# Self attention: the next batch's norm transposed and modulated in steps 7 to 10, in place of x, and split in steps 15 to 17

## What was changed

TURN_AT moves from steps 14 to 17 to steps 7 to 10, and the statistics and the norm move ahead of it. ScalarE's modulation writes back into x, in the 128 columns that the transposes have read, and no longer into a tile of its own. The rounding to the high part, also on ScalarE, leaves the modulation's step and stands in steps 15 (two), 16 (two), behind the exps; VectorE's subtraction stands in 16 (two), 17 (two), behind the masks. The dense halves of the next batch begin with value 0 at step 17 in place of qk 0 at step 19. Steps 23 and 26 lose their halves. Three splits of q and k stand closer to their rotation. The next x is loaded after the last subtraction. Weights come in the order value, q, k.

```diff
@@ -1020,20 +1020,20 @@
 ROT = [(d + HD // 2) % HD for d in range(HD)]
 
 
-DENSE = [("norm", n) for n in range(KC)] + [("qk", 0), ("qk", 1), ("value", 0), ("value", 1), ("qk", 2), ("qk", 3),
-                                            ("value", 2), ("value", 3)] + [("qk", n) for n in range(4, 8)]
+DENSE = [("value", 0), ("qk", 0), ("qk", 1), ("value", 1), ("qk", 2), ("qk", 3), ("value", 2), ("value", 3)] + [("qk", n) for n in range(4, 8)]
 
 DENSE_NOW = {0: [("value", 2, 0)], 1: [("value", 2, 1)], 2: [("value", 3, 0), ("value", 3, 1)],
              3: [("qk", 4, 0)], 4: [("qk", 4, 1)], 5: [("qk", 5, 0)], 6: [("qk", 5, 1)],
              11: [("qk", 6, 0)], 12: [("qk", 6, 1)], 13: [("qk", 7, 0)], 14: [("qk", 7, 1)]}
-DENSE_NEXT = {19: [("qk", 0, 0)], 20: [("qk", 0, 1)], 21: [("qk", 1, 0)], 22: [("qk", 1, 1)],
-              23: [("value", 0, 0)], 24: [("value", 0, 1)], 25: [("value", 1, 0)], 26: [("value", 1, 1)],
+DENSE_NEXT = {17: [("value", 0, 0)], 18: [("value", 0, 1)], 19: [("qk", 0, 0)], 20: [("qk", 0, 1)],
+              21: [("qk", 1, 0)], 22: [("qk", 1, 1)], 24: [("value", 1, 0)], 25: [("value", 1, 1)],
               27: [("qk", 2, 0)], 28: [("qk", 2, 1)], 29: [("qk", 3, 0)], 30: [("qk", 3, 1)]}
 OUT_AT = 4
-STATS_AT, APPLY_AT = (4, 6), (11, 12)
-TURN_AT = (14, 15, 16, 17)
-SPLIT_NOW = {0: 2, 1: 3, 8: 4, 9: 5, 16: 6, 17: 7}
-SPLIT_NEXT = {24: 0, 25: 1}
+STATS_AT, APPLY_AT = (2, 4), (5, 6)
+TURN_AT = (7, 8, 9, 10)
+HIGH_AT, LOW_AT = (15, 15, 16, 16), (16, 16, 17, 17)
+SPLIT_NOW = {0: 2, 1: 3, 8: 4, 9: 5, 14: 6, 16: 7}
+SPLIT_NEXT = {22: 0, 24: 1}
 ATT_LAG = LAG + HG
 
 
@@ -1059,8 +1059,8 @@
         nm = PhaseNorm(k.norm, B)
         gate_in, res_in = count("gate_in", 1, 16), count("res_in", 1, 16)
         stored = count("stored", TT, 16, base=0)
-        dense_mm = count("dense_mm", 16)
-        act_dense = count("act_dense", 8)
+        dense_mm, value_out = count("dense_mm", 12), count("value_out", KC)
+        norm_mm, norm_full = count("norm_mm", KC), count("norm_full", KC)
         cos_done, shuffled = count("cos_done", 8), count("shuffled", 8)
         sin_done, roped = count("sin_done", 8), count("roped", 8)
         qk_high, qk_low = count("qk_high", 8), count("qk_low", 8)
...
@@ -1088,16 +1087,23 @@
         probs = sb("probs", [P, PR, S])
         probs_t = sb("probs_t", [P, HG, KC, S // 2])
         att = sb("att", [P, NG, S])
-        gate, gated = sb("gate", [P, D]), full
+        gate, gated = sb("gate", [P, D]), sb("gated", [P, 2, D])
         mask_u8 = gated[:, 0, :].bitcast(U8).rearrange("p (t n) -> p t n", t=TT)
         dense, score_ps, turn_ps = [ps(f"dense{n}") for n in range(2)], [ps(f"score{n}") for n in range(2)], [ps(f"turn{n}") for n in range(2)]
         att_ps, out_ps = ps("att"), ps("out")
         w_qkv = k.ins["L1_xcond_qkv_W"]
         chunks = [(w_qkv[c * P:(c + 1) * P, j * D:(j + 1) * D], wh[:, c, j * D:(j + 1) * D], wl[:, c, j * D:(j + 1) * D],
-                   -SCALE if j == 0 else 1.0) for j in range(3) for c in range(KC)]
+                   -SCALE if j == 0 else 1.0) for j in (2, 0, 1) for c in range(KC)]
         wt = Weights(nc, ctx, "s", probs, PR, chunks)
 
+        def full(ch):
+
+            return bf["x"][:, :, ch * P:(ch + 1) * P]
+
+        def by_tile(ap):
+            return ap.rearrange("p (t n) -> p t n", t=TT)
+
 
 
 
@@ -1117,12 +1123,18 @@
                     if after:
                         late(b + 1, 1 - par, DENSE_NEXT, n - 1)
                         if n - 1 in TURN_AT:
-                            norm_out(b + 1, TURN_AT.index(n - 1), b)
+                            norm_out(b + 1, TURN_AT.index(n - 1))
                     if n % HG == 0 and n >= ATT_LAG + 1:
                         att_out(b, (n - ATT_LAG - 1) // HG, par)
                     elif n % HG == 0 and before:
                         att_out(b - 1, (n - ATT_LAG - 1 + HS) // HG, 1 - par)
                     head(b, n)
+                    if after:
+                        for ch in range(KC):
+                            if HIGH_AT[ch] == n:
+                                norm_high(b + 1, ch)
+                            if LOW_AT[ch] == n:
+                                norm_low(b + 1, ch)
                     if n in SPLIT_NOW:
                         qk_split(b, SPLIT_NOW[n])
                     if after and n in SPLIT_NEXT:
@@ -1149,7 +1161,10 @@
             for n in range(HS):
                 norm(0, n)
                 if n in TURN_AT:
-                    norm_out(0, TURN_AT.index(n), None)
+                    norm_out(0, TURN_AT.index(n))
+            for ch in range(KC):
+                norm_high(0, ch)
+                norm_low(0, ch)
             weights(0, 3 * KC)
             for n in range(HS):
                 for kind, i, half in DENSE_NEXT.get(n, ()):
@@ -1184,7 +1199,7 @@
                 sp.sem_inc(q.sem, q.credit)
 
             def load_x(b):
-                wait_apart(sp, act_dense.sem, act_dense.at(b, KC - 8))
+                wait_apart(sp, nm.low.sem, nm.low.at(b, 0))
                 sp.dma_start(bf["x"][:, :, :], row(src, b)).then_inc(nm.x_in.sem, 16)
 
             def load_res(b, first=False):
...
@@ -1265,33 +1280,32 @@
                 pool.wait_ge(added.sem, added.at(b, t + 1))
                 pool.dma_start(row(dst, b)[:, t, :], res[:, t, :]).then_inc(stored.sem, 16)
 
             pool.wait_ge(stored.sem, stored.at(B - 1, TT))
 
         @block.scalar
         def _(act):
-            for q in (act_dense, exped, turned_out, att_out):
+            for q in (norm_full, value_out, exped, turned_out, att_out):
                 act.sem_inc(q.sem, q.credit)
 
-            def norm_out(b, ch, prev):
+            def norm_out(b, ch):
                 if ch == 0:
                     act.wait_ge(nm.mod_done.sem, nm.mod_done.at(b, 1))
-                    if prev is not None:
-                        act.wait_ge(added.sem, added.at(prev, 0))
-                    else:
-                        act.wait_ge(mask_done, 1)
-                act.wait_ge(dense_mm.sem, dense_mm.at(b, ch + 1))
-                act.wait_ge(nm.low.sem, nm.low.at(b, ch - 1))
-                act.activation(full[:, ch % 2, :], dense[ch % 2][:, :], ACT.Identity, bias=bf["mod"][:, 1, ch, :],
-                               scale=bf["mod"][:, 0, ch, :]).then_inc(act_dense.sem, 1)
-                act.wait_ge(act_dense.sem, act_dense.at(b, ch + 1))
-                act.copy(xh[:, ch, :], full[:, ch % 2, :]).then_inc(nm.high.sem, 1)
+                act.wait_ge(norm_mm.sem, norm_mm.at(b, ch + 1))
+                act.activation(full(ch), by_tile(dense[ch % 2][:, :]), ACT.Identity, bias=bf["mod"][:, 1, ch, :],
+                               scale=bf["mod"][:, 0, ch, :]).then_inc(norm_full.sem, 1)
+
+            def norm_high(b, ch):
+                if ch == 0:
+                    act.wait_ge(dense_mm.sem, dense_mm.at(b, 0))
+                act.wait_ge(norm_full.sem, norm_full.at(b, ch + 1))
+                act.copy(by_tile(xh[:, ch, :]), full(ch)).then_inc(nm.high.sem, 1)
 
             def dense_out(b, kind, t, par):
                 if kind == "value":
                     u = DENSE.index((kind, t))
                     act.wait_ge(dense_mm.sem, dense_mm.at(b, u + 1))
-                    act.copy(vals[par][:, t, :], dense[u % 2][:, :]).then_inc(act_dense.sem, 1)
+                    act.copy(vals[par][:, t, :], dense[u % 2][:, :]).then_inc(value_out.sem, 1)
 
             def head(b, s):
                 act.wait_ge(turned.sem, turned.at(b, 2 * s - PR + 2))
...
@@ -1337,17 +1351,17 @@
                     norm_stats(dve, nm, bf, b, range(0, 2) if n == STATS_AT[0] else range(2, 4))
                 if n == STATS_AT[-1]:
                     of = 0 if isinstance(b, int) and b == B else b
-                    mod_copy(dve, nm, bf, mod, of, b, act_dense, act_dense.at(b, KC - 8))
+                    mod_copy(dve, nm, bf, mod, of, b, norm_full, norm_full.at(b, 0))
                 if n in APPLY_AT:
                     norm_apply(dve, nm, bf, b, range(0, 2) if n == APPLY_AT[0] else range(2, 4))
 
             def norm(b, n):
                 if not (is_first(b)):
                     norm_in(b, n, mod)
-                if n - 1 in TURN_AT:
-                    ch = TURN_AT.index(n - 1)
-                    dve.wait_ge(nm.high.sem, nm.high.at(b, ch + 1))
-                    dve.tensor_tensor(xl[:, ch, :], full[:, ch % 2, :], xh[:, ch, :].bitcast(F32), ALU.subtract).then_inc(nm.low.sem, 1)
+
+            def norm_low(b, ch):
+                dve.wait_ge(nm.high.sem, nm.high.at(b, ch + 1))
+                dve.tensor_tensor(by_tile(xl[:, ch, :]), full(ch), by_tile(xh[:, ch, :].bitcast(F32)), ALU.subtract).then_inc(nm.low.sem, 1)
 
             def dense_out(b, kind, i, par):
                 if kind != "qk":
@@ -1387,20 +1401,32 @@
                 dve.wait_ge(added.sem, added.at(b, t - 1))
```

(69 more changed lines are left out.)

## The computation

```python
x_norm = _ln(x, norm1_w) * (1 + sc_msa) + sh_msa
t = (h @ qkv_W).reshape(b, n, 3, H, HD)          # for each half h of x_norm
q, k, v = (_apply_rope(t[:, :, 0], cos, sin), _apply_rope(t[:, :, 1], cos, sin), t[:, :, 2])
...
s = jnp.einsum('bqhd,bkhd->bhqk', q, k) * scale
s = jnp.where(mask, s, jnp.finfo(s.dtype).min)
a = jax.nn.softmax(s, axis=-1)
self_out = jnp.einsum('bhqk,bkhd->bqhd', a, v).reshape(B, s, d) @ attn_out_W
x = x + g_msa * self_out
```

## Where the time went without the edit

| what | value |
| --- | --- |
| time of a launch, median | 2710.27 us |
| the profiled execution's own time, and its span | 2709.89 us, 2708.2 us |
| PE busy over the span | 2485.3 us (92%) |
| ACT, DVE, POOL busy over the span | 1262.4, 1555.7, 999.8 us |
| period of one entry of the self phase, worked out from the ends of two entries' norm transposes (989.8 us, 1339.8 us, three entries apart) | 116.7 us |
| PE busy, of the four entries' time from 829 to 1293 us | 441.3 us of 464 |
| granted TensorE clock, mean, in those stretches | 0.96 to 0.97 |
| start to start of a pair of turns and scores plus one dense half on PE (1003.77 to 1006.47 us) | 2.70 us |
| from the start of one dense half to the next work (1004.32 to 1005.68 us) | 1.36 us |

### Its profile

How to read it: one execution, slowest core, us unless ns; L and a number is a source line. 1 busy time by engine, 2 the same in 40 slices (tenths; PEclk the granted TensorE clock), 3 DMA queues, 4 the chain that set the end, 5 groups by cost and what they waited for, 6 DMA issues and landing times. The chain is left out here.

```text
span 2708.2 us, 45389 instructions
## 1 busy us (share of the span) xinstructions
PE 2485.3 (92%) x13712; PEld 1858.5 (69%) x13712; DVE 1555.7 (57%) x4076; ACT 1262.4 (47%) x2712; POOL 999.8 (37%) x1234
## 2 busy tenths in 40 slices
PE   7789999768999999999998699999699999999997
PEld 4367676456776767767675467776478888888886
DVE  3168787556666566666665377777455424442442
ACT  1155555248687777868777345454241111111110
POOL 0024444336666566665665224444301101110111
PEclk9889999979999999999999889999899999999999
DMA  9511221243232332323232212212232001100100
GB/s 274 147 64 57 79 76 57 76 132 93 77 86 73 95 98 62 106 67 93 71 93 79 67 56 69 97 66 85 73 115 78 20 31 50 51 19 32 50 35 16
DMA packets 129476, 207.43 MB, mean 77 GB/s; under 512 B 39902, under 2 KB 40671, under 8 KB 129263
## 3 DMA queue, kind: packets, MB, share of 16 engines
q1 hardware_dynamic: 119023, 171.36, 22.0%
q0 software_dynamic: 10240, 33.56, 3.3%
HBM read 115.87 MB, written 38.65 MB: 57 GB/s over the span
## 5 line engine op out<-in xcount | busy, mean ns | idle before, releaser
L1374 DVE CUSTOM_DVE_ANT_0 s_scores<-s_ps_score,s_mask_add 128x512 f32<-128x512 f32 x512 | 334.3, 687 | 276.6 <-PE s_ps_score L1443 273.0
L1258 POOL TENSOR_SCALAR s_probs<-s_probs,s_inv 128x512 f32<-128x512 f32 x512 | 348.4, 693 | 310.6 <-DVE s_inv L1381 309.2
L1301 ACT ACTIVATE s_probs<-s_scores,s_low_score 128x512 f32<-128x512 f32 x512 | 366.1, 717 | 83.0 <-DVE s_low_score L1374 64.2
L1623 ACT ACTIVATE m_hid<-m_ps_hid,m_b 128x512 f32<-128x512 f32 x128 | 88.3, 690 | 572.8 <-PE m_ps_hid L104 535.5
L1310 ACT COPY s_probs_t<-s_ps_turn 128x512 f32<-128x512 f32 x512 | 271.5, 581 | 138.6 <-PE s_ps_turn L1453 138.6
L798 POOL TENSOR_TENSOR x_probs<-x_probs,x_inv 128x308 f32<-128x308 f32 x256 | 194.7, 764 | 328.1 <-DVE x_inv L906 326.5
L1453 PEld LDWEIGHTS s_ps_turn<-ident,s_probs 128*128 128x128 f32 x2048 | 236.1, 143 | 109.2 <-issue 58.0
L1453 PE MATMUL s_ps_turn<-ident,s_probs 128*128 128x128 f32 x2048 | 275.7, 279 | 37.3 <-ACT s_probs_t L1310 37.3
L850 ACT ACTIVATE x_probs<-x_scores 128x308 f32<-128x308 f32 x256 | 118.0, 461 | 333.3 <-DVE x_scores L916 332.2
L1651 DVE CAST m_hh<-m_hid 128x512 fp32r<-128x512 f32 x128 | 54.3, 424 | 371.9 <-ACT m_hid L1623 371.9
L1595 POOL TENSOR_TENSOR m_res<-m_res,m_gated 128x512 f32<-128x512 f32 x32 | 41.4, 1295 | 486.0 <-DVE m_gated L1664 485.4
(11 more groups left out here) (165 smaller groups left out, 5356.1 us busy)
## 6 DMA issues: line engine op xcount, KB each, us to landing
s_stack<-s_high_part SPq DMA_DIRECT2D x512, 64.0 KB, 2.0
x_after_cross<-x_res POOLq DMA_DIRECT2D x64, 256.0 KB, 2.3
norm_x<-x_after_cross SPq DMA_DIRECT2D x16, 1024.0 KB, 8.0
s_stack<-s_with_cos SPq DMA_DIRECT2D x256, 64.0 KB, 2.0
p_w<-L_xcond_adaLN_W SPq DMA_DIRECT2D x9, 1024.0 KB, 14.5
norm_x<-x SPq DMA_DIRECT2D x8, 1024.0 KB, 5.4
x_res<-x SPq DMA_DIRECT2D x8, 1024.0 KB, 5.1
s_res<-x_after_cross SPq DMA_DIRECT2D x8, 1024.0 KB, 6.8
```

The lines of the kernel that those rows point to most:

```text
L1258: pool.tensor_scalar(tile, tile, inv[:, n % PR:n % PR + 1], 0.0, ALU.mult, ALU.add).then_inc(probs_done.sem, 1)
L1301: act.activation(probs[:, n % PR, :], scores[:, n % 2, :], ACT.Exp, bias=low_score[:, n % PR:n % PR + 1], scale=-1.0, accum_out=sums[:, n ...
L1374: dve.tensor_tensor_reduce(scores[:, n % 2, :], score_ps[n % 2][:, :], mask_add[:, 2 * half + n % 2, :], 1.0, BIG, ALU.add, ALU.min, low_s ...
```

## Measured

The kernel now needs 0.85% less time.

The changed kernel takes 2684.77 us, the median of four runs (2680.97 to 2687.08), beside 2709.42 us before. The ratio is 0.9915, with a 95% interval from 0.9902 to 0.9927. The profiled execution took 2686.17 us, its span was 2684.5 us. The self phase, from its first transposes of the norm to those of the next phase, fell from 988.6 us (543.0 to 1531.6) to 969.2 us (543.8 to 1512.95).

What follows compares the result with a forecast made beforehand. TensorE's work and waits were taken to bound the self phase: 3.5 us of waits and 2.5 us of slow clock off, 1.5 us back, about 4.5 us in each of seven entries, 32 us, giving 2680 us (2658 to 2706).

Steps and rivals of the forecast that it cites:

- TensorE's largest wait: Self phase, behind steps 14 to 17: TensorE waits on ScalarE's copies of transposed probabilities, 37.3 us in 28 times.
- Waits off, 3.5 us: Per entry preparing a successor: some 3.5 us of TensorE's waits go once modulation leaves the steps where ScalarE is overloaded.
- 1.5 us for the waits that stay: Per entry, 1.5 us given back: ScalarE still exceeds TensorE in steps 15 and 16, and first value halves await subtractions.
- Slow clock, 2.5 us: Per entry, 2.5 us of TensorE's slow clock goes; eight turns after the idle time took 1.94 us on a lower clock.
- The moved work, put at nothing: Two dense halves of 1.36 us go from steps 23 and 26 to 17 and 18; TensorE's work stays the same.
- 4.5 us per entry, 32 us in all: Net gain of about 4.5 us in each of the seven entries that prepare a successor, 32 us together.
- The way to slower, 2740 us: VectorE waits for rotation and statistics ahead of masks, four times 2.2 us per entry; slower by over 0.2%: chance 0.09.

## Looking back

### Why the prediction was right, and which of its terms were mis-sized

The main cause: in every entry (the 32 steps of one batch) that prepares a next batch, two engines stood in each other's way from the attention of step 15 to that of step 19, called the stretch here. In entry 3, the fourth batch's, ScalarE was busy for 16.2 of its 16.35 us, with four modulations and roundings among the exps and copies, and TensorE, with little filler, waited 3.8 us and then ran at the lower clock, which made a mean granted clock of 0.79. The change takes the modulations out of these steps and puts two dense halves in. In the mean of entries 1 to 6 the stretch fell from 16.23 to 14.16 us with two halves more in it, at a clock of 1.00, and an entry from 116.58 to 113.67 us.

**Both parts were needed.** Three runs settled this. Their entries are given in the mean of 1, 3 and 5, which don't end at the loop's jump back, and in the mean of 1 to 6; the change took 2.9 us off both (115.77 to 112.85 us, 116.58 to 113.67 us).

- With the norm's move alone, the halves beginning at step 19 as before, an entry took 115.61 and 115.94 us: 0.2 and 0.6 of 2.9.
- With the halves in 17 and 18 but ScalarE given an extra activation of 0.8 us in each of steps 15 to 18, it took 114.76 and 115.85 us: 1.0 and 0.7 of 2.9.
- With the kernel before and twelve matmuls that nothing reads laid into TensorE's idle time in steps 17 and 18, it took 114.77 and 115.79 us: 1.0 and 0.8 of 2.9.

As launches they took 0.9978, 0.9984 and 0.9981 of the time before, against 0.9915 with the change.

**Direction and mechanism: right.** The prediction read TensorE's largest wait, 37.3 us on ScalarE's copies of the transposed probabilities, and placed it behind steps 14 to 17; it is 17.1 us now. It said that the total work of TensorE stays and that idle time and slow clock go; matmul counts are equal, and busy time fell by 16 us. The predicted 2680 us with its range from 2658 to 2706 us holds the measured 2684.77 us. It did not say what would limit next. With ScalarE relieved, the turns of step 17 (the transposes of probabilities that close the step) wait for VectorE, which does two subtractions and a split of q and k ahead of the reciprocal that GpSimd's normalisation needs. They start 8.07 us after the attention of step 15 in the changed kernel and 8.05 us with the halves back at step 19, so the half in step 17 fills a wait that is there without it.

**Waits off, 3.5 us, less 1.5 us for the waits that stay: right in the stretch, too much for the entry.** In the stretch of entry 3 a wait of 3.8 us became 1.7 us: 2.1 us off, where the prediction had 2.0. Over the entry idle time fell by only 0.9 us (4.57 to 3.68 us). What came back stands elsewhere, 0.4 us more ahead of the attention of step 15 and 0.5 us ahead of that of step 23, where nothing but the scores is left between the last turns and the attention, which must wait for their copies.

**Slow clock, 2.5 us: the right size.** From the turns of step 18 to the attention of step 19 TensorE has the same work before and after, without a wait, and took 5.32 and 2.81 us: 2.5 us. The time at the lower clock was 6.9 us in this stretch, of which some 1.6 us, by estimate (6.9 less 5.32), lay in the wait ahead and cost nothing. All of it comes back only because ScalarE is relieved too. The kernel before, with TensorE's idle time filled, kept the clock at 1.00 in four of six entries and took 4.12 us for this piece, as TensorE then waited 0.99 us for a subtraction behind ScalarE's rounding; such an entry was 1.2 us shorter. On the cause of the fall, the Trainium skill says in "TensorE: Matmul & The Clock Gate", section "A second HAM failure mode: psum-queue depth-cycling", that small idle times between groups of matmuls, when they are frequent, let the clock fall and rise again and again. The traces agree in so far as no long wait was there: the waits ahead of the slow turns were 1.59 and 2.17 us.

**The moved work, put at nothing: this is what made the sum too large.** The prediction let TensorE's work stay the same and so priced a dense half alike wherever it stands. In entry 3 the two halves in steps 17 and 18, beside waits, kept TensorE busy for 1.65 and 1.51 us (983.30 to 984.95 and 987.05 to 988.56) in place of 1.36 each, 0.44 us more. The two that left steps 23 and 26 gave back 0.77 and 0.63 us in place of 1.36 each, 1.32 us less, of which 0.5 us is the new wait of step 23. With value 1's first half put at step 23 that stretch of four steps took 0.77 us more, and the next, without it, only 0.28 us less. So of the 4.6 us that waits and clock gave in the stretch (2.1 and 2.5), some 1.8 us went for the moved halves. That is an estimate from these differences; it leaves 2.8 us, and entry 3 gained 2.6 us and the mean entry 2.9.

**4.5 us per entry, 32 us in all: too large, by a half.** Measured were 2.9 us per entry and 19.4 us over the self phase (988.6 to 969.2 us). That the launch came within 5 us of the forecast is in part luck, and owes something to what the change doesn't touch: the second cross attention took 424.4 us in the profile before and 418.0 in that after, with the same code. In the four other kernels' profiles it took 421.8 to 423.9 us, so no cause in the change is claimed for it.

**The way to slower, 2740 us: it did not come.** In the prediction's rival VectorE was to wait on GpSimd's rotation, and for the norm's statistics, ahead of the masks, four times per entry by 2.2 us. Its waits in the self phase after, total us, times, longest:

```profile
DVE s_scores L1388 <- PE s_ps_score L1469: 258.8, 152, 5.1
...
DVE s_high_part L1379 <- POOL s_with_cos L1267: 0.3, 1, 0.3
```

The splits, one step behind the rotation, waited 0.3 us in all, and no wait for the norm's reciprocal root stands in the list. That this is because VectorE masks another step before it comes to them, as the prediction held likely, fits the order of the program but was not tested by itself. VectorE's order does hold TensorE back in one place that the prediction did not name, the turns of step 17 above.

### What to carry to other kernels

Where two engines limit a stretch in turn, moving one engine's load away, or filling the other, gives a fraction; look at both busy times and the granted clock of that stretch before you price either alone, and move them together. A filler's price is that of its place: in a step whose next work waits for a copy anyway, a half of 1.36 us cost 0.77 us, and in idle time that brings the clock down even useless matmuls paid. Price a low clock by the work that ran at it, here 5.32 us in place of 2.81, and not by all the time at the lower level, part of which is idle; and expect less back where another engine is nearly full, 1.2 us here.

### What the runs showed of the hardware

Extra work on TensorE made the kernel faster: 12 more matmuls per entry in idle time, and entries 2, 3, 5 and 6, where the clock of the stretch was 1.00, were 0.5 to 2.4 us shorter than before (3, 5 and 6 took 114.2 to 114.3 us in place of 114.7 to 116.6 us). In entries 1 and 4, where it was 0.92 and 0.91, they were 0.5 and 0.3 us longer.

The same schedule need not give the same clock. With the halves back at step 19 the stretch was at 0.77 to 0.80 in entries 1, 2, 3 and 5 and at 0.88 in entries 4 and 6, and entry 6 was 1.3 us shorter than 3 and 5. The last entry, with the same instructions in the changed kernel and with the halves back at step 19, took 102.3 us at a clock of 0.84 or more in each of its stretches and 104.9 us at 0.76 or more.

At the loop's jump back, every second entry, TensorE waits 1.7 to 2.5 us ahead of the first scores with nothing in the profile that releases it. After it the clock fell in entry 2 of the kernel before and of three of the experiments (0.91 in that stretch), and not in the changed one, where the wait was 2.3 us. The wait of before, TensorE's from 925 to 935 us:

```profile
PE s_ps_score L1443 <- issue: 2.4, 1, 2.4
```
